# A graph network's move pass: three of eight tiles looked up by TensorE, products in four row groups, tables kept by partition

**Profiler page.** One profiled execution on the slowest core, in us unless ns is written; L12 is line 12 of the kernel. 1 busy time (PEld: TensorE's weight loads), 2 busy tenths in 40 slices (PEclk: granted clock), 3 DMA queues, 4 the chain that ended last, 5 costly groups with the idle time before them and its releaser, 6 DMA issues. The chain is left out here.

```text
span 21275.0 us, 251980 instructions
## 1 busy us (share of the span) xinstructions
PE 12297.5 (58%) x69532; PEld 9552.6 (45%) x69532; DVE 11748.7 (55%) x35444; ACT 3881.1 (18%) x7351; POOL 14161.7 (67%) x14282
## 2 busy tenths in 40 slices
PE   2222053899945555555379995555333328998464
PEld 1111053444435555555334443555333328888464
DVE  4555675555535555555322225777544437888575
ACT  0000074455510000000023331000000000000584
POOL 2777374577757777777357775777577766777573
PEclk8555597899977777777555556777655559999776
DMA  1000243456678888888454448999511122112674
GB/s 28 3 3 3 62 151 107 172 230 231 232 190 258 257 259 258 257 258 257 100 102 134 131 132 210 318 318 318 174 28 28 28 26 29 33 33 32 159 194 103
DMA packets 2174602, 3109.80 MB, mean 146 GB/s; under 512 B 1421362, under 2 KB 1660402, under 8 KB 2135986
## 3 DMA queue, kind: packets, MB, share of 16 engines
q0 software_dynamic: 645152, 1571.89, 27.1%
q1 hardware_dynamic: 1241170, 1214.97, 18.9%
q10 hardware_dynamic: 288192, 321.96, 4.4%
HBM read 1759.53 MB, written 1348.08 MB: 146 GB/s over the span
## 5 line engine op out<-in xcount | busy, mean ns | idle before, releaser
L1047 PE MATMUL c_sums<-c_rows,c_onehot 128*128 128x128 f32 x23296 | 3548.4, 327 | 3097.0 <-DVEq L1022 3097.0
L1047 PEld LDWEIGHTS c_sums<-c_rows,c_onehot 128*128 128x128 f32 x23296 | 3488.7, 243 | 3157.1 <-DVEq L1022 2441.1
L546 POOL DMA_INDIRECT rec_dst<-sbp_step_rec,sbp_row x1568 | 1501.3, 957 | 939.6 <-issue 481.7
L546 POOL DMA_INDIRECT rec_src<-sap_step_rec,sap_row x1568 | 1501.5, 958 | 862.1 <-issue 494.9
L1243 DVE TENSOR_TENSOR c_rows<-c_rows,c_weights 128x256 f32<-128x256 f32 x3328 | 1120.1, 411 | 1702.9 <-DMA c_rows<-z_even,c_recs 1702.9
L991 POOL DMA_INDIRECT c_rows<-z_odd,c_recs x1664 | 1574.7, 946 | 669.2 <-issue 505.5
L1674 POOL DMA_INDIRECT mx_rows<-q_table,mx_recs x1664 | 1575.6, 947 | 661.3 <-issue 490.0
L991 POOL DMA_INDIRECT c_rows<-z_conv,c_recs x1664 | 1579.4, 949 | 649.8 <-issue 491.5
L1558 POOL DMA_INDIRECT mv_rows<-t_table,mv_recs x1664 | 1579.7, 949 | 589.4 <-issue 504.8
L991 POOL DMA_INDIRECT p_rows<-h_table,p_recs x1664 | 1573.4, 946 | 575.3 <-issue 506.5
L991 POOL DMA_INDIRECT c_rows<-z_even,c_recs x1664 | 1576.6, 947 | 508.0 <-issue 508.0
(11 more groups left out here) (423 smaller groups left out, 20342.8 us busy)
## 6 DMA issues: line engine op xcount, KB each, us to landing
z_conv<-mv_z SPq DMA_DIRECT2D x104, 2400.0 KB
z_even<-sbp_product SPq DMA_DIRECT2D x294, 800.0 KB
z_odd<-sbp_product SPq DMA_DIRECT2D x196, 1200.0 KB
sums_pairs<-c_carried ACTq DMA_DIRECT2D x416, 512.0 KB, 4.8
sums_att<-at_carried SPq DMA_DIRECT2D x208, 528.0 KB, 3.0
sums_knots<-kn_carried SPq DMA_DIRECT2D x208, 504.0 KB, 2.8
at_lo_all<-lo_rows SPq DMA_DIRECT2D x208, 256.0 KB, 3.8
kept_rows<-mx_rows SPq DMA_DIRECT2D x208, 144.0 KB
```

Source lines behind the costliest of these rows:

```text
L546: pool.indirect_dma_start(out=rec, out_offset=bass.IndirectOffsetOnAxis(ap=row[:, q, j:j + 1], axis=0), in_=step_rec[:, q, j, :], in_offse ...
L1047: ins = pe.matmul(sums[out](q % 2, j), onehot[:, q % 2, j, :], rhs, start=a == 0, stop=a == len(operands) - 1)
```

**Starting point.**

- median of 3 runs: 21,296.28 us (21,265.57 to 21,324.47)
- the profiled execution: 21,276.72 us, span 21,275.0 us
- TensorE busy: 12,297.5 us (58%)
- VectorE busy: 11,748.7 us (55%)
- ScalarE busy: 3,881.1 us (18%)
- GpSimd busy: 14,161.7 us (67%)
- mean granted TensorE clock: 0.72 of full speed
- DMA: 3,109.80 MB, mean 146 GB/s

**Task.**

```python
h = elu(spline_conv(ones, row, col, basis, idx, stn1_w, stn1_b))
h = elu(spline_conv(h, row, col, basis, idx, stn2_w, stn2_b))
h = elu(h @ stn3_w + stn3_b)
t = h @ stn4_w + stn4_b                                   # [N, 3]
new_pseudo = clip(pseudo + t[col] - t[row], 0.0, 1.0)     # the move pass
basis2, idx2 = spline_basis(new_pseudo)
z = einsum('ni,kio->nko', x, conv_w)                      # 125 products a node
out = segment_sum(einsum('es,eso->eo', basis2, z[col * K + idx2]), row)
```

**Change tried.** In the move pass five of a chunk's eight tiles are still gathered; for the other three, TensorE multiplies a one-hot of the low 7 bits of the node with the whole table `look` (98 blocks x 3 words, in three bf16 parts), adds a huge number to all blocks but the right one, and VectorE takes the minimum over the blocks. The turned one-hots come from rows that the preparation stores (`turns`) and that are broadcast to all partitions, not from transposes. The products for `z_conv` are made for four blocks at a time, each on its own 32 partitions. Node tables (`h_table`, `t_table`, `q_table`) are stored as `(p b)` in place of `(b p)`, with node numbers recomputed for it (`swizzle`); the first layer norm no longer stores its table; the target preparation has two buffers; the edge lists are loaded as 112 and 15 partitions in place of 127; padding records get distinct node numbers in place of 0. The diff, cut to its core (of the new move pass and `turn_quads` only what stands after the change):

```diff
+SPREAD = FULL // 16 * 16
...
+HIGH = 3
+LOW = CH - HIGH
+TURN = CH + 2 * HIGH
...
-                    sp.dma_start(table[:, 0:D].rearrange("(b p) f -> p b f", p=P), hs[:, :, :]).then_inc(stored, 16)
+                    sp.dma_start(table.rearrange("(p b) f -> p b f", p=P), hs[:, :, :]).then_inc(stored, 16)
...
-                dve.memset(fill[:, :, 0:1], -1.0).then_inc(filled, 1)
+                dve.tensor_scalar(small[:, 0:1], k["part"][:, :], float(N // P - 2), None, ALU.mult)
+                dve.drain()
+                dve.tensor_scalar(fill[:, :, 1], k["iota"][:, 0:152], small[:, 0:1], None, ALU.add)
+                dve.memset(fill[:, :, 0:1], -1.0)
+                dve.drain().then_inc(filled, 1)
                 dve.memset(recs[:, :, :], 0.0)
-                dve.wait_ge(loaded, 32 * (1 + len(raw)))
+                dve.wait_ge(loaded, 48 * (1 + len(raw)))
...
-                    sp.dma_start(tile[0:FULL, :], src[0:FULL * L * w].rearrange("(p l) -> p l", l=L * w)).then_inc(loaded, 16)
+                    for low, high in ((0, SPREAD), (SPREAD, FULL)):
+                        sp.dma_start(tile[low:high, :], src[low * L * w:high * L * w].rearrange("(p l) -> p l", l=L * w)).then_inc(loaded, 16)
...
-R1 = dict(lo=0, col=8, keep=16, hats=24, words=144)
+R1 = dict(lo=0, col=8, keep=16, hats=24, by_part=144, words=152)
...
+                        swizzle(dve, col, col_i, col_wide, one[:, q, :, R1["by_part"]:R1["by_part"] + CH].bitcast(I32))
+                        dve.tensor_scalar(col_i[:, 2, :], col_i[:, 0, :], P - 1, None, ALU.bitwise_and)
+                        dve.tensor_copy(turn[:, q, :, 0:CH], by_chunk(lo))
+                        dve.drain()
+                        for side in range(2):
+                            dve.tensor_copy(turn[:, q, :, CH + side * HIGH:CH + (side + 1) * HIGH],
+                                            by_chunk(col_i[:, 2 - side, :])[:, :, LOW:])
...
+                        act.dma_start(piece_of(turn_rows, n), turn[:, q]).then_inc(stored[q], 16)
...
+def swizzle(dve, col, whole, spread, by_partition):
+
+
+    dve.tensor_copy(whole[:, 0, :], col)
+    dve.tensor_scalar(spread[:, :], col, float(NB), None, ALU.mult)
+    dve.drain()
+    dve.tensor_scalar(whole[:, 1, :], whole[:, 0, :], 7, None, ALU.logical_shift_right)
+    dve.drain()
+    dve.scalar_tensor_tensor(by_partition, whole[:, 1, :].rearrange("p (c t) -> p c t", t=CH), float(1 - NB * P),
+                             spread[:, :].rearrange("p (c t) -> p c t", t=CH), ALU.mult, ALU.add)
...
-                    wait(sp, packed, i)
-                    sp.dma_start(r[:, :, :].rearrange("p (c t) w -> p c (t w)", t=CH), piece_of(rec3, i)).then_inc(loaded, 16)
-                    sp.wait_ge(packed, i + 1)
-                    sp.dma_start(piece_of(r4, i), out[:, :, :]).then_inc(stored, 16)
-                    sp.dma_start(piece_of(lo_pieces, i), lo[:, :, :]).then_inc(stored, 16)
-                looped(sp, NC // PIECE, body)
-                sp.wait_ge(stored, 32 * (NC // PIECE))
+                    for q in range(2):
+                        wait(sp, packed[q], i)
+                        sp.dma_start(r[:, q].rearrange("p (c t) w -> p c (t w)", t=CH), piece_of(rec3, i * 2 + q)).then_inc(loaded[q], 16)
+                looped(sp, NC // PIECE // 2, body)
...
+def turn_quads(nc, name, k, src, groups, dst):
+
+        transposed, moved = ph.sem("transposed"), ph.sem("moved")
+        rounds = [range(n, min(n + 4, groups)) for n in range(0, groups, 4)]
+            @block.tensor
+            def _(pe):
+                for n, quads in enumerate(rounds):
+                    if n >= 2:
+                        pe.wait_ge(moved, n - 1)
+                    for g, b in enumerate(quads):
+                        ins = pe.transpose(t_ps[n % 2][:, g * P:(g + 1) * P], src[:, 4 * b:4 * b + 4, :].rearrange("p b f -> p (b f)"),
+                                           k["ident"][:, :])
+                    ins.then_inc(transposed, 1)
+                for n, quads in enumerate(rounds):
+                    dve.wait_ge(transposed, n + 1)
+                    dve.tensor_copy(dst[:, quads.start * P:quads.stop * P], t_ps[n % 2][:, 0:len(quads) * P]).then_inc(moved, 1)
...
+def move_pass(nc, k, rec, r1, turns, table, look, spread, moved, turned_src, weights, z_table):
+    W, DEEP, PARTS = 4, 8, 10
+    PIECE_Z = weights.shape[1] // PARTS
+    KEPT = 5
+    QUADS = ((0, 1), (2,), (3,), (4,), (5, 6), (7,), (8,), (9,))
+    FAR = 2.0 ** 50
     with Phase(nc, "mv") as ph:
+        cols = ph.sb("cols", [P, DEEP, CH])
+        raw = ph.sb("raw", [P, DEEP, CH, WA])
+        tabs = ph.sb("tabs", [P, DEEP, CH, 3 * W], BF16)
+        turn = ph.sb("turn", [P, 4, P, TURN], BF16)
+        away = ph.sb("away", [P, P, CH + HIGH], BF16)
+        turned = ph.sb("turned", [P, 2, P, CH + HIGH], BF16)
+        far = ph.sb("far", [P, 2, P, HIGH], BF16)
+        far_part = ph.sb("far_part", [P, 1])
         own = ph.sb("own", [P, CH, W])
+        rows = ph.sb("rows", [P, 4, CH, W])
+        out = ph.sb("out", [P, 4, CH, 3])
         operand = ph.sb("operand", [P, 2, P])
+        z = [ph.sb(f"z{r}", [P, 4, PIECE_Z]) for r in range(KEPT)]
+        l_ps = ph.ps("l", [P, 512])
+        picks = ph.ps("picks", [P, HIGH, 512])
+        z_ps = ph.ps("z_ps", [P, 4, 512])
+        part_set = ph.sem("part_set")
+        picked = [ph.sem(f"picked{r}") for r in range(2)]
+        z_made, z_low, z_high, z_stored = ([ph.sem(f"{n}{g}") for g in range(PARTS)] for n in ("zm", "zl", "zh", "zs"))
+        loaded, gathered, turn_made, looked, finished, stored = (ph.ring(n, DEEP) for n in ("ld", "ga", "tu", "lo", "fi", "st"))
         rec3 = rec.rearrange("(c p t) w -> c p (t w)", p=P, t=CH)
         spread4 = spread.rearrange("(c t) (n w) -> c n t w", t=CH, w=3 * W)
+        z_quads = z_table.rearrange("(i g p m) f -> i p g (m f)", g=4, p=P, m=KW)
         with nc.Block() as block:
             @block.sync
             def _(sp):
                 def step(c, q, m):
+                    before, n4 = some_before(q, m, 4, DEEP)
                     wait(sp, finished[q], c(1, m - 1))
+                    wait(sp, turn_made[before], c(1, n4))
+                    n = chunk(c, q, m, DEEP)
+                    sp.dma_start(turn[:, q % 4].rearrange("p e t -> p (e t)"), at(turns, n).partition_broadcast(P)).then_inc(loaded[q], 16)
+                    sp.dma_start(cols[:, q, :], at(r1[:, :, R1["by_part"]:R1["by_part"] + CH], n)).then_inc(loaded[q], 16)
                     sp.dma_start(raw[:, q].rearrange("p t w -> p (t w)"), at(rec3, n)).then_inc(loaded[q], 16)
                     sp.dma_start(tabs[:, q], at(spread4, n)).then_inc(loaded[q], 16)
                 def store_z(c, q, m):
+                    for g in QUADS[q]:
+                        sp.wait_ge(z_low[g], c(1, m))
+                        sp.wait_ge(z_high[g], c(1, m))
+                        sp.dma_start(at(z_quads, c.i + (m - 1))[:, :, g * PIECE_Z:(g + 1) * PIECE_Z], z[g % KEPT][:, :, :]).then_inc(z_stored[g], 16)
+                def store(c, q, m):
+                    sp.wait_ge(finished[q], c(1, m))
+                    sp.dma_start(at(moved, chunk(c, q, m, DEEP)), out[:, q % 4].rearrange("p t w -> p (t w)")).then_inc(stored[q], 16)
+                stages(sp, [(0, step), (2, store_z), (4, store)], DEEP)
+                for q in range(DEEP):
+                    sp.wait_ge(stored[q], 16 * (NC // DEEP))
+                for g in range(PARTS):
+                    sp.wait_ge(z_stored[g], 16 * (NC // DEEP))
             @block.gpsimd
             def _(pool):
+                def gather(c, q, m):
+                    free, n = some_before(q, m, 4, DEEP)
+                    pool.wait_ge(loaded[q], c(64, m))
                     wait(pool, finished[free], c(1, n))
                     pool.nop(nofuse=True)
+                    for j in range(LOW):
+                        pool.indirect_dma_start(out=rows[:, q % 4, j, :], out_offset=None, in_=table,
+                                                in_offset=bass.IndirectOffsetOnAxis(ap=cols[:, q, j:j + 1].bitcast(I32), axis=0)
                                                 ).then_inc(gathered[q], 16)
+                stages(pool, [(0, gather)], DEEP)
+            @block.scalar
+            def _(act):
+                act.wait_ge(part_set, 1)
+                def make_turned(c, q, m):
+                    free, n = some_before(q, m, 2, DEEP)
+                    act.wait_ge(loaded[q], c(64, m))
+                    act.activation(away[:, :, :], turn[:, q % 4, :, 0:CH + HIGH], ACT.Square, bias=k["part"][:, :], scale=-1.0)
+                    act.drain()
+                    wait(act, looked[free], c(1, n))
+                    act.activation(turned[:, q % 2], away[:, :, :], ACT.Relu, bias=1.0, scale=-1.0)
+                    act.activation(far[0:NB, q % 2], turn[0:NB, q % 4, :, CH + HIGH:], ACT.Square, bias=far_part[0:NB, :], scale=-FAR)
```

(219 more changed lines are left out.)

28 lines of the change are left out of this document (7 added, 21 removed).

**After the run.**

| | before | after |
|---|---|---|
| median | 21,310.38 us (4 runs, 21,265.57 to 21,325.01) | 20,047.96 us (4 runs, 20,022.44 to 20,052.05) |
| span of the profiled execution | 21,275.0 us | 20,020.7 us |
| mean granted TensorE clock | 0.72 | 0.756 |

The account below looks back on a forecast made before the run. The prediction took lookup and finish alternating on one PSUM buffer to bound the move pass at 1,550 us. Sum: 21,296 - 600 (move pass) - 400 (table stores) - 150 (lists) - 50 (preparation), about 20,090 us, range 19,550 to 20,600.

Parts of the forecast that it names:

- The main cause: Move pass, about 2,150 us: GpSimd's gathers nearly back to back and TensorE as full, so the change acts mainly there.
- The row groups run side by side: Move pass: z products cost 443 us if the four row groups run side by side, 1,770 us one after the other.
- way to the slower side: Move pass: row groups one after the other, TensorE 2,594 us, pass some 3,400 us, kernel near 21,950 us; slower 0.07.
- The move pass was mis-sized: Move pass: 1,550 us after the change, 600 us less.
- lookup (3.9 us) and finish (2 us) alternate on one buffer: Move pass: with one PSUM buffer and part of the z work between, about 7.4 us a chunk, 1,550 us.
- The bound named first: Move pass: with five gathers in eight, GpSimd needs 1,040 x 1.255 = 1,305 us.
- The table stores: Between stages: one store falls away and four become long rows, saving 400 us.
- the price of 80 us a store: Table stores between stages: about 80 us each by estimate, beside a first gather's wait of up to 139.5 us.
- The lists: Both sorts: first lists waited for 137 us, 16 DMA engines busy a fifth of the time; over all engines saves about 150 us.
- The last term: Target preparation: double buffering less the added columns and weight copies saves 50 us.

**Why the prediction was right.**

The time forecast, 20,090 us, is 42 us from the measured 20,048 us. The direction and the place of the gain were reasoned rightly; that the number came so close is luck in part, as terms of its sum were off by up to 292 us in opposite directions and nearly cancelled.

**The main cause holds.** The kernel got faster because the move pass went from 2,112 to 1,312 us, 800 of 1,254 us, and that took both halves of the new pass. With five gathers in eight but the four products on one row group the pass took 2,331 us (TensorE busy 2,249); with row groups but eight gathers it took 2,089 us (GpSimd without a pause); with five gathers in the pass as it was before, 1,982 us (TensorE busy 1,966). With both it took 1,312 us. The page before showed GpSimd at 67% and TensorE at 58% of the whole span; in this stage they were at 1,580 busy us plus 505 of issue, and at 1,998 us, of 2,112.

**The row groups run side by side.** The products for `z_conv` now stand four at a time on 32 partitions each, the four row groups. The forecast left their cost open between 443 us (side by side, a quarter of before) and 1,770 us and took the first; it came to 334 us. Side by side gives less than a factor of four: timelines of TensorE show a step of four products at 1.09 us on four row groups, and at 3.49 us on one group where the records stand at the faster of their two lengths (1.98 and 6.76 us at the slower), 3.2 to 3.4 times. The rest of the fall from 1,770 to 334 us goes with the granted clock, 0.50 before and 0.83 after. After, at 11,006 and 10,484 us; with one row group, at 10,642 and 10,589 us:

```profile
11006.01 1.09 PE L1640 MATMUL mv_z_ps<-moving_w,mv_operand 32*128 32x480 f32 x8
...
10484.22 1.98 PE L1640 MATMUL mv_z_ps<-moving_w,mv_operand 32*128 32x480 f32 x8 [8.18 <-ACT mv_z L1593]
```

```profile
10642.22 3.49 PE L1640 MATMUL mv_z_ps<-moving_w,mv_operand 32*128 32x480 f32 x8
...
10589.20 6.76 PE L1640 MATMUL mv_z_ps<-moving_w,mv_operand 32*128 32x480 f32 x8
```

The Trainium skill, "TensorE: Matmul & The Clock Gate", section "Measured speedup vs the span model", gives 3.07 for four row tiles of 32 rows; the trace agrees roughly with its 3.2 to 3.4.

The forecast's way to the slower side, row groups one after the other, was priced too high: with the four products on one row group the pass took 2,331 us and the kernel 21,077 us, not 3,400 and 21,950 us. TensorE was busy 2,249 us there in place of the 2,594 us added up, and the waits on the single buffers had been counted too dear.

**The move pass was mis-sized: 600 us forecast, 800 measured.** The step that failed is that lookup (3.9 us) and finish (2 us) alternate on one buffer with part of the z work between them, 7.4 us a chunk, so that the pass takes 1,550 us (of 2,150 us, where the trace has 2,112 us). The lookup was priced at half the clock; the pass ran at a granted clock of 0.83 in place of 0.50, TensorE was busy 910 us where 1,267 had been added up, and the alternation fitted under the five gathers (6.3 us a chunk): with three gathers a chunk the pass still ran in 5.9 us a chunk. The bound named first, 1,305 us of gathers, was the right one.

**The table stores were mis-sized: 400 us forecast, about 80 measured.** The step that failed is the price of 80 us a store, taken from a wait of up to 139.5 us of the first product for a gather from a fresh table. That wait counts all the time in which TensorE had nothing to do since the stage before. The store itself was short: before, it was issued at 15,293.4 us and the first gather of the pass began at 15,309.2 us, 15.8 us later; after, at 14,110.8 and 14,119.1 us, 8.3 us. The stages with such stores gained 13, 59, 8 and 29 us, about 108 together, but 29 of the 59 us lie ahead of the store, in products that did not change and ran at another granted clock. Before, after, and in the run with three gathers a chunk, whose stage is that of after:

```profile
10486.33:10623.64 137.31, 73.41 (x324) 63.14 (x325) 72.03 (x42) 28.06 (x33) 0.00 (x0) 0.50 0.00 0
...
10193.70:10301.67 107.97, 43.96 (x324) 39.02 (x325) 72.03 (x42) 28.06 (x33) 0.00 (x0) 0.66 0.00 0
...
10195.51:10332.93 137.42, 73.41 (x324) 63.21 (x325) 72.03 (x42) 28.07 (x33) 0.00 (x0) 0.50 0.00 0
```

So about 80 us are the stores', read from the two traces; no run put the old stores back.

**The lists were undersized: 150 us forecast, 213 measured.** The reading was that 16 DMA engines were busy a fifth of the time. Earlier in the load the share is 0.06, one engine. With the load in one piece of 127 partitions put back, the two counting stages lost their gain (213 us). The Trainium skill, "DMA: Bandwidth & Descriptors", section "Why a DMA increments its semaphore by 16 and not by 1", says that a tile of 127 partitions goes to one engine and a count that 16 divides goes to sixteen; the trace agrees, with 0.06 at 27 GB/s before and 0.66 at 184 GB/s after (that stretch holds other stores too).

**The padding was left out of the sum.** With node 0 in all padding records put back, the four other passes took 144 us more and the move pass 16 us more; in the change these four had gained 123 us. The last term, double buffering in the target preparation less the added columns, was forecast at 50 us and came to 13 us.

Together: 200 us more in the move pass, 63 in the lists and 123 from the padding, against 292 us less in the stages with the stores (108 for 400) and 37 in the preparation: 57 us net on the span, close to the 42 us by which the medians missed.

**What to carry to other kernels.**

Where two engines both fill a stage, cutting one shows almost nothing: here 23 us for the products alone, 130 us for the gathers alone, 800 us for both; so read each engine's busy plus issue time within the stage, not over the span, and after the change read what stands next (here the DMA engines, 90 us behind). A wait on an engine that was idle anyway (139.5 us here) is not the price of the transfer that ended it; take the price from the issue and the next stage's first instruction (15.8 us). Padding that points at one address is not free (about 160 us here), and a partition count that splits badly, here 127, can leave the load at a DMA share of 0.06 (213 us here).

**What was not expected of the hardware.**

Gathers whose 128 rows are one and the same row were much slower to land than others: 38.0 to 46.3 us in the pair pass's last chunks with old padding, against 6.0 us at most with spread padding. Pointing the padding at one node cost the four passes outside the move pass 22 to 63 us each; the mechanism was not tested, and the time to landing may hold waiting behind earlier gathers.

TensorE's granted clock in the move pass was 0.50 (1.2 GHz throughout) where it was busy 1,966 of 1,982 us, 0.55 at 2,249 of 2,331, 0.65 at 1,083 of 2,089 and 0.83 at 910 of 1,312: means of a stretch, between the levels of 1.2 and 2.4 GHz. In the third of these passes TensorE had the smaller share of busy time and yet the lower clock than in the fourth. In the dense stage, ahead of its table store, the same products took 137 us at 0.50 in three runs and 108 us at 0.66 in four others, which moves a kernel's time by 29 us without any change there.
